# Four stacked graph-attention layers on eight cores: layer 2's exponential sums of the fifth pair of graphs by ScalarE's accumulator instead of VectorE's reductions

**Trace summary.** One profiled execution on the slowest core, in us unless ns is written; L12 is line 12 of the kernel. 1 busy time (PEld: TensorE's weight loads), 2 busy tenths in 40 slices (PEclk: granted clock), 3 DMA queues, 4 the chain that ended last, 5 costly groups with the idle time before them and its releaser, 6 DMA issues. The chain is left out here.

```text
span 189.5 us, 5674 instructions; the slowest of 8 cores (187.1 to 189.5 us)
## 1 busy us (share of the span) xinstructions
PE 181.7 (96%) x1746; PEld 168.1 (89%) x1746; DVE 157.4 (83%) x675; ACT 139.1 (73%) x458; POOL 78.7 (42%) x90
## 2 busy tenths in 40 slices
PE   7999999999999999999899999999999999999882
PEld 7989999899998998999799999999988999987661
DVE  1477789888967989967788868987999999999984
ACT  2238479356999999996999763556989989799241
POOL 0074477798952261205552560852350540102300
PEclk9999999999999999999999999999999999999998
DMA  6967995200000000020253001000000001002103
GB/s 143 216 180 203 224 200 190 55 0 3 3 0 9 24 5 0 3 79 4 37 150 96 3 0 55 5 0 5 0 5 0 0 3 61 2 0 61 55 0 111
DMA packets 10332, 10.39 MB, mean 55 GB/s; under 512 B 704, under 2 KB 9024, under 8 KB 10304
## 3 DMA queue, kind: packets, MB, share of 16 engines
q1 hardware_dynamic: 10160, 9.78, 20.1%
q10 hardware_dynamic: 144, 0.26, 0.4%
HBM read 7.94 MB, written 2.10 MB: 53 GB/s over the span
## 5 line engine op out<-in xcount | busy, mean ns | idle before, releaser
L789 ACT ACTIVATE te_sb<-te_sb,nmax 128x128 f32<-128x128 f32 x128 | 45.2, 399 | 1.7 <-DVE nmax L1089 1.6
L1089 DVE CUSTOM_DVE_ANT_0 te_sb<-ps,pair_bias_sb 128x128 f32<-128x128 f32 x128 | 28.7, 285 | 1.4 <-PE ps L600 1.2
L733 ACT ACTIVATE e_sb<-leaky_sb,nmax 128x128 f32<-128x128 f32 x48 | 18.8, 395 | 8.8 <-DVE nmax L993 4.6
L1263 POOL TENSOR_TENSOR x<-o_sb,x 128x512 f32<-128x512 f32 (+1 forms) x9 | 10.5, 1166 | 34.2 <-DVE o_sb L1144 30.2
L719 ACT ACTIVATE xhi<-ps 128x512 fp32r<-128x512 f32 (+1 forms) x25 | 14.5, 581 | 8.9 <-PE ps L507 8.9
L611 PE MATMUL ps<-table,te_sb 128*128 128x128 f32 x128 | 18.2, 274 | 0.2 <-DVE o_sb L1144 0.2
L767 ACT ACTIVATE ptm_sb<-ps 128x512 f32<-128x512 f32 (+1 forms) x32 | 16.9, 568 | 1.7 <-PE ps L611 1.6
L921 DVE TENSOR_TENSOR xlo<-ps,xhi 128x512 fp32r<-128x512 f32 (+1 forms) x25 | 16.6, 663 | 1.8 <-ACT xhi L719 1.5
L576 PE MATMUL ps<-fp_sb,pt_sb 128*128 128x256 f32 x64 | 16.4, 387 | 0.3 <-ACT pt_sb L743 0.3
L507 PE MATMUL ps<-table,x 128*128 128x128 f32 x96 | 14.9, 276 | 0.9 <-POOL x L1263 0.8
L611 PEld LDWEIGHTS ps<-table,te_sb 128*128 128x128 f32 x128 | 14.5, 141 | 1.3 <-issue 0.7
(11 more groups left out here) (136 smaller groups left out, 558.5 us busy)
## 6 DMA issues: line engine op xcount, KB each, us to landing
x<-in_x SPq DMA_DIRECT2D x8, 256.0 KB, 6.4
xt<-in_x_turned SPq DMA_DIRECT2D x7, 256.0 KB, 5.8
out<-y SPq DMA_DIRECT2D x7, 256.0 KB, 2.4
adj<-in_adj SPq DMA_DIRECT2D x8, 128.0 KB, 5.2
rows<-in_later_rows SPq DMA_DIRECT2D x2, 256.0 KB, 10.2
xt<-in_x_turned ACTq DMA_DIRECT2D x1, 256.0 KB, 3.2
w<-in_fc_w_t SPq DMA_DIRECT2D x1, 256.0 KB, 4.1
te_sb<-in_Wk_t SPq DMA_DIRECT2D x1, 256.0 KB, 9.0
```

The lines of the kernel that those rows point to most:

```text
L733: last = act.activation(at(e[n], pair)[:, g, :], at(lk[n], pair)[:, g, :], ACT.Exp, scale=scale, bias=at(nmax[n], pair)[:, g:g + 1], accum ...
L789: last = act.activation(at(te2, pair)[:, j, c, g, :], at(te2, pair)[:, j, c, g, :], ACT.Exp, scale=-1.0, bias=at(nmax2, pair)[:, j, c, g:g ...
L1089: last = dve.tensor_tensor_reduce(at(te2, pair)[:, j, c, g, :], bank_of(f"sc{j}", whole(pair))[:, (c * G + g) * P:(c * G + g + 1) * P], at ...
```

**Old kernel.**

| what | value |
|---|---|
| time, median of 3 runs | 190.64 us (190.55 to 209.78) |
| the profiled execution's own time | 191.25 us |
| its span, slowest core | 189.5 us (cores: 187.1 to 189.5 us) |
| PE (TensorE matmul) busy | 181.7 us, 96% |
| DVE (VectorE) busy | 157.4 us, 83% |
| ACT (ScalarE) busy | 139.1 us, 73% |
| POOL (GpSimd) busy | 78.7 us, 42% |

**Task.**

```python
def _L2_gnn_ref(x, adjacency, W_q, b_q, W_k, b_k, W_v, b_v, w_g, b_g):
    Q = (x @ W_q + b_q).reshape(B, N, H, hd)      # H = 8 heads, hd = 32
    K = (x @ W_k + b_k).reshape(B, N, H, hd)
    V = (x @ W_v + b_v).reshape(B, N, H, hd)
    scores = jnp.einsum('bihd,bjhd->bhij', Q, K) / jnp.sqrt(jnp.float32(hd))
    soul_bias = (x @ w_g[:D])[:, :, None] + (x @ w_g[D:])[:, None, :] + b_g
    scores = scores + (soul_bias + jnp.log(adjacency + EPS))[:, None, :, :]
    attn = jax.nn.softmax(scores, axis=-1)
    out = jnp.einsum('bhij,bjhd->bihd', attn, V).reshape(B, N, D)
    return out + x
x = _L0_gnn_ref(x, adj, ...)
x = _L1_gnn_ref(x, adj, ...)
x = _L2_gnn_ref(x, adj, ...)
x = _L3_gnn_ref(x, adj, ...)
```

**Change tried.** The constant `SUMMED`, from which pair on VectorE makes the sums, goes from 4 to 5. With it ScalarE's sixteen exponentials of pair 4 write their row sums through the accumulator, VectorE's four steps `sm2_0:4` to `sm2_3:4` are gone from its order, and the inverse of pair 4's sums waits for ScalarE's exponentials instead of VectorE's sums. Nothing else in any order moves.

```diff
-SUMMED = 4
+SUMMED = 5
...
-rinv1:6 bias2:4 lo1:7 lo2:5 sc1:4 row1:7 sc3:4 sum1:6 sc0:4 stats1:6 sm2_1:4 mean1:6 sc2:4 ac2:5 sm2_3:4 v2c:5 xn1:6
-sm2_2:4 zm1:7 sm2_0:4 bias2:5 rinv2:4 rinv1:7 sc0:5 sc1:5 sc3:5 lo2:6 sum1:7 rinv3:3 sc2:5 stats1:7 sm2_3:5 mean1:7
+rinv1:6 bias2:4 lo1:7 lo2:5 sc1:4 row1:7 sc3:4 sum1:6 sc0:4 stats1:6 mean1:6 sc2:4 ac2:5 v2c:5 xn1:6
+zm1:7 bias2:5 rinv2:4 rinv1:7 sc0:5 sc1:5 sc3:5 lo2:6 sum1:7 rinv3:3 sc2:5 stats1:7 sm2_3:5 mean1:7
```

**After the run.** Slower: a run takes 0.59% more time than it did.

| | before | after |
|---|---|---|
| time, median of 7 runs | 190.69 us | 191.87 us |
| ratio, 95% interval | | 1.0059 [1.0043, 1.0075] |
| span of the profiled execution, slowest core | 189.5 us | 189.8 us |
| VectorE busy | 157.4 us | 155.1 us |
| ScalarE busy | 139.1 us | 140.5 us |

The kernel became 1.2 us slower (0.6%), clear of the noise. One of the seven runs of each kernel took 210 us, in a slower state of the chip (after the change two cores had a granted clock of 0.856 in it), and is left out of the ratio. VectorE lost 2.3 us of work and ScalarE gained 1.4 us. Two spans of two executions differ also by how early the loads land (the first of pair 4's exponentials starts between 128.2 and 130.7 us on the cores of the two traces), so what follows counts from that first exponential.

The account below looks back on a forecast made before the run. The prediction took ScalarE's part to lie on the path, delaying TensorE's scores and then VectorE's minima, with VectorE full from there: 190.6 + 1.0 = 191.6 us, range 190.5 to 192.6 us.

Parts of the forecast that it names:

- 1.0 us of loss: Score minima of the sixth pair on VectorE: begin about 1.0 us later, hardly any won back, added to 190.6 us.
- What the reads cost ScalarE: Pair 4's exponentials on ScalarE: sixteen accumulator reads at 0.08 us each, 1.3 us more.
- What of it reaches the keys: ScalarE up to the sixth pair's keys' copy: no gap except before the stretch, so the copy comes about 1.3 us later.
- VectorE's relief: Four reductions off VectorE, 4 x 0.60 = 2.4 us: come too early, VectorE then idles ahead of the sixth pair's minima.
- What carries the delay to the end: Behind the sixth pair's scores: VectorE, at 10.00 us in 10, begins its minima 1.0 us later and wins hardly any back.
- the term of the sum: VectorE's later start on the sixth pair's score minima, about 1.0 us, added to 190.6 us.
- TensorE's 1.3 us: The sixth pair's scores and all that TensorE has queued behind them come about 1.3 us later.
- the sign: Whole kernel: slower, 191.6 us; chances faster by over 2% 0.01, within 2% 0.97, slower by over 2% 0.02.

**Why the prediction was right, and where it was off.**

The prediction was 191.6 us within 190.5 to 192.6 us; the kernel took 191.87 us, against 190.69 us before. The prediction's 1.0 us of loss came out as 1.2 us. The main cause of the loss is as it was said: sixteen accumulator reads, added to the exponentials of pair 4, hold ScalarE longer ahead of its copy of the keys of the sixth pair (pair 5), TensorE waits for that copy before the pair's scores, and nothing behind the scores wins the time back. With only the reads added and VectorE's reductions kept, the kernel took 191.69 us; from pair 4's first exponential to the scores went 10.04 us, as after the change (10.05 us), against 8.91 us before. From the scores to the end went 49.9 to 50.0 us in every kernel.

**What the reads cost ScalarE: too small, by about a sixth.** The prediction divided the merged row of twelve exponentials (3.73 us) by twelve, 0.31 us each, against 0.39 us with a read, and so had 16 x 0.08 = 1.3 us. That row's length also holds the last one's full 0.40 us and a wait of 0.11 us for VectorE's minima. In the kernel in which nobody sums pair 4, the twelve go from 133.38 to the next start at 136.89 us, 0.29 us each. With reads they go from 133.32 to 137.97 us, 0.39 us each. So a read costs 0.095 us and sixteen cost 16 x 0.095 = 1.52 us.

**What of it reaches the keys: not all, which the prediction missed.** It held that ScalarE has no gap between the first of pair 4's exponentials and the keys' copy. There were two, and they took in 0.3 us. One is the 0.11 us above. The other stands in ScalarE's timeline of before (core 4), where the copy of layer 1's product starts 0.60 us after the exponential ahead of it; after the change it starts 132.60 - 132.21 = 0.39 us after it:

```profile
132.73 0.39 ACT L733 ACTIVATE e_sb<-leaky_sb,nmax 128x128 f32<-128x128 f32 x1
133.03 0.19 ACT L733 ACTIVATION_READ_ACCUMULATOR e_sb<-leaky_sb,nmax 128x1 f32 x1
133.33 0.84 ACT L758 ACTIVATE tt_sb<-ps,tt_bias 128x256 f32<-128x256 f32 x2
```

1.52 - 0.21 - 0.11 = 1.2 us is left, and the keys' copy ended 1.13 us later (9.69 instead of 8.56 us, medians of the cores). The two misses nearly cancelled, which is luck: 1.3 us foreseen, 1.14 us measured at the scores.

**VectorE's relief is worth next to nothing: right.** Four reductions fewer freed 2.4 us, and after the change VectorE idled 2.7 us in the last 6 us ahead of the minima of pair 5's scores, where the timeline of before lists no idle time. With the relief alone, ScalarE left as it was, the kernel took 190.66 us beside 190.83 us, and the scores came 0.11 us earlier.

**What carries the delay to the end: the wrong engine.** The prediction had both TensorE's queue 1.3 us later and VectorE's minima 1.0 us later, and took the second as the term of the sum, since VectorE is full behind it; no row showed where the 0.3 us between the two went. The minima did start 0.94 us later, because VectorE had been 0.19 us behind the scores before (1.49 us from the scores' start to the minima, 1.30 us after the change). But the end moved by 1.14 us, which is what the scores on TensorE moved by. The other runs say the same, counted from the first exponential. With four copies put on ScalarE the scores moved by 0.80 us, the minima by 0.61 us and the end by 0.84 us; with the sums of pair 4 made by nobody the scores came 0.11 us earlier, the minima 0.29 us and the end 0.1 us. So the term of the sum was the delay of TensorE's queue, 1.14 us, and not VectorE's; that the forecast of 191.6 us came so near is luck in part. With TensorE's 1.3 us it would have been 191.9 us.

The windows show why nothing is won back. Behind the scores TensorE was already full before the change (core 4, first number behind the length), as it is after it:

```profile
141.00:145.00 4.00, 4.00 (x57) 3.48 (x55) 3.92 (x29) 3.61 (x10) 0.17 (x1) 1.00 0.00 0
145.00:150.00 5.00, 5.00 (x42) 4.89 (x43) 4.54 (x20) 4.82 (x16) 1.61 (x2) 1.00 0.00 0
...
160.00:170.00 10.00, 9.96 (x127) 8.87 (x126) 9.81 (x52) 8.62 (x26) 1.29 (x1) 1.00 0.01 2
```

TensorE's timeline lists no wait for 32.8 us behind the start of the scores, before (139.59 to 172.37 us) and after (139.87 to 172.71 us), and then the same five waits, 2.2 us in all, in both. ScalarE is not what binds there: some 2 us behind the keys' copy it waits for TensorE's transposes, 0.51 us before and 0.90 us after. No run gave TensorE less to do there, so this part is read from the traces and not tried.

**It is the place on ScalarE, not its total.** Four copies of 0.80 us in all, put between the exponentials and the keys' copy, made the kernel 191.57 us, against 190.83 us for the kernel before beside it. The same four, put where ScalarE waited 1.6 us for VectorE's minima, made it 190.53 us, no slower than before.

The Trainium skill, in "Perfetto Trace Analysis", section "Optimizing Scalar/DVE Operations", says that if VectorE is saturated, offloading some work to ScalarE may make sense. Here VectorE was the busier of the two over the whole span (83% against 73%), and the offload lost 1.2 us. The shares of the span mislead: in the stretch where the change acts ScalarE was full too, 5.00 us of 5 against VectorE's 4.89 (fourth and third number behind the length, core 4 before):

```profile
134.00:139.00 5.00, 5.00 (x45) 4.90 (x43) 4.89 (x21) 5.00 (x17) 1.16 (x2) 1.00 0.00 0
```

The Trainium skill, in "Perfetto Trace Analysis", section "Optimization Strategy", advises to find the gaps on the engine in question and the semaphore that each waits for. That this trace bears out: the 0.45 us ahead of the scores on TensorE, released by ScalarE, told the sign.

**What to carry to other kernels.**

Before work is moved between two engines, look at what each of them hands on next behind the place where it changes. Work taken away just ahead of a wait for somebody else turns into idle time; work added just ahead of a result for which a third engine already waits is paid in full, less what small gaps on the way take in (1.5 us became 1.1 us here). Take the cost of an instruction from start to next start in a row that isn't merged, and search the stretch for small gaps, which merged rows hide.

**What the runs showed of the hardware that had not been expected.**

- A read of ScalarE's accumulator is listed at 0.19 to 0.20 us (mean 198 ns on the page of before), but adds only 0.095 us from one exponential's start to the next (0.39 us with it, 0.29 us without). It begins before the exponential's listed end (a read at 130.09 us, behind an exponential listed from 129.78 to 130.18 us), and the next exponential, at 130.18 us, begins before the read's. Sixteen times the listed length would be 3.2 us; the engine was held 1.5 us. The Trainium skill, in "Perfetto Trace Analysis", section "Optimizing Scalar/DVE Operations", says of the data-access overhead of each ScalarE or VectorE instruction that the latency in a profile is about twice the time that the engine is busy, since the write's acknowledgement overlaps the next instruction. The trace agrees for this read: 0.19 us listed, 0.095 us held.
- A plain copy of 128 x 128 values holds ScalarE for 0.20 us and an exponential of the same size, whose bias is a column of a tile, for 0.29 us. The Trainium skill, in "ScalarE: Activation LUTs", section "What ACT_TABLE_LOAD costs", has about 93 ns for each such operand. Four copies in a row took 0.80 us and twelve exponentials 3.51 us, start to next start, which agrees with it, though copy and exponential differ in the function too, and no run here parts the two.
